# Two mixture-of-experts layers and their attentions on one core: the block table and padding rows made at the end of the stage that routes, and one pass of the shared expert moved from its expert stage into the routing stage before it

## The chip, the cores and the metric

One NeuronCore of one Trainium2 chip runs the whole program in one launch. The metric is the device time of one launch in microseconds (us): 2389.33 us, the median of three runs (2386.40 to 2393.30).

## The reference, cut to what matters

The input x is 16 sequences of 256 tokens of width 128 (4096 tokens, 32 tiles of 128 rows). Six blocks are applied in turn, each as a residual on a layer-normalised x:

```python
x = x + 0.5 * L0_ffn(norm(x))     # full attention inside, then top-1 of 8 experts (relu, 128 -> 512 -> 128)
x = x + L0_attn(norm(x))          # causal attention with ALiBi
x = x + 0.5 * L0_ffn(norm(x))
x = x + 0.5 * L1_ffn(norm(x))     # no attention: top-2 of 8 gated experts plus a shared one
x = x + L1_attn(norm(x))          # banded attention
x = x + 0.5 * L1_ffn(norm(x))
```

The block that the change is about is L1_ffn:

```python
gates = top-2 of softmax(h @ gate_W.T)
routed = sum over e of gates[e] * ((silu(h @ w1_e) * (h @ w3_e)) @ w2_e)
shared = ((silu(h @ w1_s) * (h @ w3_s)) @ w2_s) / 8      # width 512 in all
return 0.5 * shared + 0.5 * routed
```

## The kernel before, in words

The program is a list of stages (`macaron`, L1715), each a block of instruction streams, one for each engine, closed by a clearing of its semaphores and a barrier of all engines (`Phase.close`, L302). The stages are: load; full attention with routing for layer 0; expert stage, layer 0; causal and full attention with routing for layer 0; expert stage, layer 0; **route stage** for layer 1 (`route_phase`, L1338); **first layer-1 expert stage**; banded attention with routing for layer 1; second layer-1 expert stage; final. x stays in SBUF as `c.X`.

**Load** (`load_phase`, L184). SyncE (SP) issues all loads. Its last transfer is the layer-0 weights `w0` (L224), 4096 KB, that nothing waits for there. The first attention stage begins with four small position tables on the same queue (L782); SP waits for them (L825) before it may store the first operand parts (L803).

**Routing.** For each sequence of 256 tokens the class `Route` normalises two tiles into `rows` (L1386 in the route stage), turns them on TensorE (L527), copies them back as `hT` (ScalarE, L536), forms the logits (L545), and picks one or two experts in a chain of some twenty small VectorE operations (`choices` and `take_slots`, L549 to L656, interleaved in the route stage). Counts of tokens for each expert come from five small matmuls (L608 to L612). VectorE's last operation of a sequence casts the slot numbers (`s_idx`, L655); then GpSimd (POOL) writes the rows into DRAM by two indirect DMAs for each choice (L673), so four a sequence for layer 1. `rows` is a ring of three. In the route stage `Front.combine` (L373 to L393) first adds the expert output of the stage before to x and takes its statistics, POOL makes the inverse root (L413, L414), SP writes the normalised rows a second time for the shared expert (`scatter_shared`, L699) and loads the layer-1 weights in 16 pieces of 432 KB (L1356). All engines run the 19 bodies of `run_pipeline` (L259), seven written out and nine in a loop, with sequence i in `combine`, i-1 in the normalisation, i-2 in `choices`, i-3 in `take_slots`.

**Expert stages** (`moe_phase`, L1414). Rows lie in DRAM sorted by expert, each expert's region padded to whole blocks of 128. A block is: load 128 rows (SP, L1593), turn them (TensorE, L1647), copy as `xT` (ScalarE), up matmuls with the expert's weights (L1639), activation (ScalarE; Silu at L1552 for layer 1) and, for layer 1, the product (VectorE, L1530), down matmuls (L1655), copy of the output (VectorE, L1543), and an indirect write to `outs` by token (POOL, L1609). Layer 0 has 32 + 7 = 39 blocks. Layer 1 has 64 + 7 = 71 routed blocks, and ahead of them 32 **shared blocks** (`SHARED_BLOCKS`, L60), which use the shared expert's weights; their rows need no table. For a routed block ScalarE and VectorE stage the weights into `ws` (L1537, L1572), after reading the expert number from the table into registers (`look_up`, L1459).

Each expert stage first makes the **block table**: VectorE copies the running counts into `padrow` (L1494) and computes for each block its row and expert in twelve more operations (L1502 to L1522). SP's `pad()` (L1576) reads eight rows from `padrow` into registers, issues eight DMAs of padding rows (L1583), waits for them and for the table. For layer 0 this stands ahead of the first row load; for layer 1 behind the sixth shared one:

```python
for i in range(-5, blocks):
    if i + 5 == (6 if layer else 0):
        pad()
```

**Banded attention** works through units of two heads; TensorE's next scores (L1159, L1174) wait for VectorE's row maximum (L1025) of the unit before. Between two of these maxima `Front.combine` adds three terms to x, two gated ones (L381) and the shared expert's output (L384), and takes statistics (L388, L393).

## Time and profile before

| what | value |
|---|---|
| median of three runs | 2389.33 us |
| the profiled execution's own time | 2397.99 us |
| its span, first to last instruction | 2396.2 us |
| busy in the span: TensorE (PE) | 1835.7 us, 77% |
| weight loads of TensorE (PEld) | 1375.5 us, 57% |
| VectorE (DVE) | 1369.7 us, 57% |
| ScalarE (ACT) | 1035.2 us, 43% |
| GpSimd (POOL) | 871.6 us, 36% |
| DMA | 199.78 MB, 83 GB/s |

In a row of the timeline stand the start, the time from there to the end of the last of the merged instructions, the engine, the line, the operation, what it writes and reads, and in brackets how long the engine had been idle and what ended that. A float32 matmul has two records. PEclk is TensorE's granted clock as a share of its upper level (2.4 GHz); 0.50 is the lower level (1.2 GHz).

### The profile page before, as it was taken

Reading aid. Unit: us, or ns where it says so; the run is one execution under the profiler, and the core shown is the slowest. Engines: PE = TensorE matmul, PEld = TensorE weight load, DVE = VectorE, ACT = ScalarE, POOL = GpSimd, SP = SyncE. Lnnn points to the kernel's source line nnn. Section 1 sums busy time; section 2 is a strip of 40 time slices with the busy share of each in tenths; the row PEclk is TensorE's granted clock in tenths of the full one; section 3 lists DMA queues with packets and bytes.
Section 4 is the critical chain, followed back from the end, with each engine's and each line's share of the span. In section 5 each row is a group of like instructions: output and inputs, shape, how many; then the busy total and the mean of one; then the engine's idle time right before and its main releaser. Section 6 shows DMA issues by size and latency. Waiting matters only on the chain. (4 is left out here: it accounts for less than half of the span.)

```text
span 2396.2 us, 53971 instructions
## 1 busy us (share of the span) xinstructions
PE 1835.7 (77%) x19288; PEld 1375.5 (57%) x19288; DVE 1369.7 (57%) x4022; ACT 1035.2 (43%) x1914; POOL 871.6 (36%) x1185
## 2 busy tenths in 40 slices
PE   0688784939999887874932499995598887699992
PEld 0345444925555454443921499994254454699991
DVE  2799953226666789963256434442478886334445
ACT  0477662415555667752411124442154444234440
POOL 3354522422222345422446433332234443233330
PEclk9799987959999989987955699997699999799996
DMA  6434311234444333411234211111444441111115
GB/s 214 104 91 113 97 28 44 58 78 110 102 103 102 96 105 88 116 36 38 63 107 123 67 49 50 49 50 45 106 116 121 120 115 38 51 48 48 50 48 148
DMA packets 233168, 199.78 MB, mean 83 GB/s; under 512 B 27323, under 2 KB 208699, under 8 KB 232722
## 3 DMA queue, kind: packets, MB, share of 16 engines
q1 hardware_dynamic: 204626, 158.48, 26.2%
q0 software_dynamic: 15232, 31.62, 4.0%
q10 hardware_dynamic: 13056, 6.29, 0.9%
q8 instruction: 160, 2.62, 0.5%
q14 instruction: 94, 0.77, 0.1%
HBM read 107.52 MB, written 93.08 MB: 84 GB/s over the span
## 5 line engine op out<-in xcount | busy, mean ns | idle before, releaser
L889 ACT ACTIVATE prob<-ps 128x1024 f32<-128x1024 f32 (+2 forms) x512 | 454.4, 888 | 332.6 <-PE ps L1192 330.0
L1025 DVE TENSOR_REDUCE m<-ps 128x4 f32<-128x1024 f32 (+1 forms) x384 | 416.7, 1085 | 153.9 <-PE ps L1174 146.1
L1609 POOL DMA_INDIRECT outs<-y,x_in x284 | 271.6, 956 | 546.4 <-DVE y L1543 545.8
L1639 PE MATMUL ps<-xT,ws 128*128 128x128 f32 x2896 | 361.2, 276 | 0.0
L1639 PEld LDWEIGHTS ps<-xT,ws 128*128 128x128 f32 x2896 | 349.4, 193 | 2.4
L1530 DVE TENSOR_TENSOR hidT<-sg,ps 128x512 f32<-128x512 f32 x206 | 141.5, 687 | 335.2 <-ACT sg L1552 335.2
L1655 PE MATMUL ps<-w,hidT 128*128 (+1 forms) x2272 | 300.3, 275 | 1.2 <-DVE hidT L1530 1.2
L1655 PEld LDWEIGHTS ps<-w,hidT 128*128 128x128 f32 x2272 | 276.0, 192 | 1.7 <-issue 1.6
L1552 ACT ACTIVATE sg<-ps 128x512 f32<-128x512 f32 x206 | 123.0, 597 | 336.8 <-PE ps L1639 336.8
L1174 PE MATMUL ps<-k,q 48*128 48x256 bf16 (+2 forms) x2304 | 194.3, 258 | 90.3 <-DVE m L1025 68.9
L1210 PE MATMUL ps<-prob,v 128*32 128x256 f32 (+4 forms) x4608 | 255.1, 342 | 0.4
L1174 PEld LDWEIGHTS ps<-k,q 48*128 48x128 bf16 (+1 forms) x2304 | 67.8, 96 | 236.1 <-DVE m L1025 113.3
L1192 PE MATMUL ps<-q,k 55*128 55x256 bf16 (+2 forms) x2304 | 189.2, 252 | 12.4 <-DMA q<-mT 5.7
L1023 DVE TENSOR_REDUCE m<-ps 128x2 f32<-128x256 f32 (+1 forms) x256 | 130.5, 552 | 109.9 <-PE ps L1174 109.9
L1210 PEld LDWEIGHTS ps<-prob,v 128*32 128x32 f32 x4608 | 127.1, 112 | 65.2 <-issue 24.6
L1159 PE MATMUL ps<-mask,idb 128*128 128x320 bf16 x512 | 118.5, 315 | 48.0 <-DVE m L1025 36.3
L1543 DVE COPY y<-ps 128x128 f32<-128x128 f32 x284 | 80.9, 285 | 118.3 <-PE ps L1659 116.0
L1647 PE MATMUL ps<-idf,x_in 128*128 128x128 f32 x284 | 79.4, 280 | 79.9 <-DMA x_in<-rows 79.9
L1192 PEld LDWEIGHTS ps<-q,k 55*128 55x128 bf16 x2304 | 84.8, 96 | 96.3 <-issue 63.4
L1639 PE MATMUL ps<-xT,w 128*128 128x128 f32 x1024 | 129.2, 281 | 0.0
L1639 PEld LDWEIGHTS ps<-xT,w 128*128 128x128 f32 x1024 | 123.7, 198 | 0.4 <-ACT xT L1562 0.4
L1157 PE MATMUL ps<-mask,idb 128*128 128x256 bf16 x512 | 102.1, 282 | 25.0 <-DVE m L1023 15.3
(294 smaller groups left out, 2843.3 us busy)
## 6 DMA issues: line engine op xcount, KB each, us to landing
parts<-part SPq DMA_DIRECT2D x128, 192.0 KB
q<-parts SPq DMA_DIRECT2D x128, 192.0 KB, 3.4
k<-parts SPq DMA_DIRECT2D x128, 192.0 KB, 4.4
x_in<-rows SPq DMA_DIRECT2D x284, 66.0 KB, 1.9
parts<-part SPq DMA_DIRECT2D x128, 128.0 KB
parts<-part SPq DMA_DIRECT2D x128, 64.0 KB
w<-in_w SPq DMA_DIRECT2D x16, 432.0 KB, 4.1
A<-outs SPq DMA_DIRECT2D x48, 128.0 KB, 2.7
```

Of the source, the lines that this page charges most:

```text
L889: nc.scalar.activation(prob[:, unit % 4, :, 0:width], second_ps[:, :, 0:width], ACT.Exp, scale=SCALE).then_inc(exp_done.sem, 1)
L1023: ins = nc.vector.reduce_max(m[:, qt, :, u], first_ps[:, :, at:at + kind.keys[qt][1]], AX)
L1025: ins = nc.vector.reduce_max(m[:, :, :, u], first_ps[:, :, 0:kind.first_width].rearrange("p h (t k) -> p t h k", t=2), AX)
L1159: nc.tensor.matmul(ps[:, h, 0:kind.width], c.idb[:, :], c.mask[:, at:at + kind.width], start=True, stop=False)
L1174: ins = nc.tensor.matmul(first_ps[:, h, at:at + count], c.q[half, r, u, qt * P:(qt + 1) * P], c.k[half, r, u, lo:lo + count], start=kind.f ...
L1192: ins = nc.tensor.matmul(second_ps[:, h, at:at + count], c.k[half, r, u, kt * P:(kt + 1) * P], c.q[half, r, u, lo:lo + count], start=kind. ...
L1210: ins = nc.tensor.matmul(pv_ps[32 * h:32 * h + 32, to:to + count], c.v[:, g % VDEEP, kt, 4 * j + h, :], prob[:, (2 * j + h // 2) % 4, h % ...
L1530: nc.vector.tensor_tensor(hidT[:, (i + 1) % 2, :], sg[:, (i + 1) % 2, :], up_ps[(i + 1) % 2][1], ALU.mult).then_inc(hid_done.sem, 1)
L1552: ins = nc.scalar.activation(sg[:, (i + 1) % 2, :], up_ps[(i + 1) % 2][0], ACT.Silu)
L1609: nc.gpsimd.indirect_dma_start(out=c.outs[:, :], out_offset=bass.IndirectOffsetOnAxis(ap=x_in[:, i % TURN, D:D + 1].bitcast(I32), axis=0), ...
L1639: ins = nc.tensor.matmul(up[w][:, f * P:(f + 1) * P], weights[:, f * P:(f + 1) * P], xT[:, (i + 1) % 4, :], start=bool(layer), stop=bool(l ...
L1655: ins = nc.tensor.matmul(y_ps[i % 2], hidT[:, i % 2, f * P:(f + 1) * P], c.w[:, bass.ds(e * stride + (ups * FF + f * D), D)], start=f == 0 ...
```

## The change

Four things are changed. (1) The table and the padding move into a class `Table`, whose VectorE part (`fill`) and SP part (`pad`, `settle`) run at the end of each stage that routes, once the last sequence has its slots; the expert stages begin with their row loads. (2) The shared expert of the first layer-1 expert stage is computed in the route stage, from `hT` as it lies there, 256 tokens at a time: eight up matmuls of 256 columns (two for each 128 of the 512 hidden units), Silu on ScalarE, a product on VectorE (`middle`), eight down matmuls, and an addition straight into x (`add_shared`). The first layer-1 expert stage loses its 32 shared blocks, the route stage its `scatter_shared`, and the banded attention the third term of `combine`; the second layer-1 expert stage keeps its shared blocks. (3) The shared expert's weights (128 x 1536 float32, 768 KB) are loaded in the load stage behind `w0`; the 16 pieces shrink to 384 KB. (4) The route stage is written out without a loop, its ring `rows` is five deep with a semaphore for each place, and its order is new: sequence i in `combine`, i-1 in normalisation, logits, up matmuls and `choices`, i-2 in `middle`, down matmuls and `take_slots`, i-3 in `add_shared` and the scatter.

```diff
-W1_PIECE = (EXPERTS + 1) * W1 // SEQS
+W1_PIECE = EXPERTS * W1 // SEQS
+ROWS_DEEP = 5
...
             sp.dma_start(c.w[:, 0:EXPERTS * W0], t["w0"]).then_inc(c.weights, 16)
+            sp.dma_start(c.w[:, EXPERTS * W1:], t["w1"][:, EXPERTS * W1:]).then_inc(c.shared_weights, 16)
...
+class Table:
+    def fill(self, nc, dve):
+        nc.vector.tensor_copy(c.padrow[:, :], c.run[:, :]).then_inc(self.padrow_ready.sem, 1)
...
+    def pad(self, nc, sp, t):
+        sp.wait_ge(self.padrow_ready.sem, self.padrow_ready.after(0))
...
+        for e in range(EXPERTS):
+            sp.dma_start(self.c.rows[bass.ds(rows[e], P), :], t["pads"][e * P:(e + 1) * P, :]).then_inc(
+                self.padded.sem, 16)
+    def settle(self, sp):
+        sp.wait_ge(self.padded.sem, self.padded.after(0))
...
 def attention_phase(nc, c, t, n, parts):
...
             sp.wait_ge(max_in.sem, max_in.after(items - 1))
+            blocks_of.pad(nc, sp, t)
+            blocks_of.settle(sp)
...
                         take_slots(i - 6, 2, 3, 4)
+            dve.wait_ge(last.slots.sem, last.slots.after(SEQS - 1))
+            blocks_of.fill(nc, dve)
...
 def route_phase(nc, c, t, n):
...
         def _(sp):
+            for i in bodies:
+                f.fetch(nc, sp, i, i % DEEP)
                 if live(i - 1):
+                    piece = slice((i - 1) * W1_PIECE, i * W1_PIECE)
                     sp.dma_start(c.w[:, piece], t["w1"][:, piece]).then_inc(c.weights, 16)
+            blocks_of.pad(nc, sp, t)
+            blocks_of.settle(sp)
...
         def _(pool):
+            for i in bodies:
+                rt.scatter(nc, pool, i - 3, (i - 3) % ROWS_DEEP)
+                f.rsqrt(nc, pool, i)
+                rt.name_rows(nc, pool, i, i % ROWS_DEEP, ROWS_DEEP)
...
+            def normalise(b):
+                dve.wait_ge(f.rs_steps.sem, f.rs_steps.after(b))
+                if b >= ROWS_DEEP:
+                    dve.wait_ge(*rt.sent(b - ROWS_DEEP))
...
+            def middle(b):
+                dve.wait_ge(s_silu.sem, s_silu.after(b))
+                dve.wait_ge(s_up.sem, s_up.after(b))
+                if b >= 1:
+                    dve.wait_ge(s_down.sem, s_down.after(b - 1))
+                nc.vector.tensor_tensor(hid[:, :, :], sg[:, :, :], up_ps[1], ALU.mult).then_inc(s_hid.sem, 1)
+            def add_shared(b):
+                dve.wait_ge(s_down.sem, s_down.after(b))
+                x = c.X[:, 2 * b:2 * b + 2, :]
+                nc.vector.scalar_tensor_tensor(x, y_ps.rearrange("p (k d) -> p k d", k=2), 0.25 / EXPERTS, x, ALU.mult,
+                                               ALU.add).then_inc(s_added.sem, 1)
+            for i in bodies:
+                if live(i - 1):
+                    normalise(i - 1)
+                if live(i - 2):
+                    middle(i - 2)
+                f.combine(nc, dve, i, i % DEEP)
+                if live(i - 3):
+                    add_shared(i - 3)
                 for part in range(rt.choice_parts):
+                    rt.choices(nc, dve, i - 1, (i - 1) % ROWS_DEEP, logit_ps, part)
+                    rt.take_slots(nc, dve, i - 2, (i - 2) % ROWS_DEEP, count_ps, part)
+            dve.wait_ge(rt.slots.sem, rt.slots.after(SEQS - 1))
+            blocks_of.fill(nc, dve)
...
         def _(act):
+            for i in bodies:
+                rt.take_hT(nc, act, i - 1, hT_ps)
+                rt.double(nc, act, i - 1, (i - 1) % ROWS_DEEP)
+                if live(i - 1):
+                    act.wait_ge(s_up.sem, s_up.after(i - 1, 1))
...
+                    nc.scalar.activation(sg[:, :, :], up_ps[0], ACT.Silu).then_inc(s_silu.sem, 1)
+                rt.gate_exp(nc, act, i - 1, (i - 1) % ROWS_DEEP)
...
         def _(pe):
+            pe.wait_ge(c.shared_weights, 16)
+            for i in bodies:
+                b = i - 1
+                if live(b):
+                    rt.transpose(nc, pe, b, b % ROWS_DEEP, hT_ps)
+                    rt.logits(nc, pe, b, logit_ps)
+                    if b >= 1:
+                        pe.wait_ge(s_hid.sem, s_hid.after(b - 1))
+                    for w in range(2):
+                        for m in range(CHUNKS):
+                            ins = nc.tensor.matmul(up_ps[w][:, m, :], c.w[:, at + w * FF + m * P:at + w * FF + (m + 1) * P],
+                                                   rt.hT[:, :], start=True, stop=True)
+                        ins.then_inc(s_up.sem, 1)
+                b = i - 2
+                if live(b):
+                    pe.wait_ge(s_hid.sem, s_hid.after(b))
...
+                    for k in range(2):
+                        for m in range(CHUNKS):
+                            ins = nc.tensor.matmul(y_ps[:, k * D:(k + 1) * D], hid[:, m, k * P:(k + 1) * P],
...
+                b = i - 1
+                if live(b):
+                    rt.counts(nc, pe, b, b % ROWS_DEEP, count_ps)
...
-                  lambda n: moe_phase(nc, c, t, n, 1),
-                  lambda n: attention_phase(nc, c, t, n, [("band", 3, 1)]),
-                  lambda n: moe_phase(nc, c, t, n, 1),
+                  lambda n: moe_phase(nc, c, t, n, 1, 0),
+                  lambda n: attention_phase(nc, c, t, n, [("band", 2, 1)]),
+                  lambda n: moe_phase(nc, c, t, n, 1, TILES),
```

## Rows read from the trace of the kernel before

**Rows 1.** Busy time of route stage, banded attention, shared blocks: clock, DMA share, GB/s last.

```profile
1214.60:1352.40 137.80, 32.08 (x176) 22.81 (x176) 80.18 (x544) 14.45 (x48) 82.06 (x112) 0.50 0.40 114
...
1658.10:2056.10 398.00, 296.25 (x3680) 163.83 (x3680) 269.34 (x992) 157.89 (x321) 150.61 (x192) 0.87 0.38 98
...
1360.00:1440.00 80.00, 80.00 (x718) 80.00 (x718) 25.14 (x57) 21.88 (x57) 26.81 (x28) 1.00 0.20 51
```

**Rows 2.** Timeline, TensorE, two neighbouring shared blocks: their first up matmuls.

```profile
1404.10 1.95 PE L1639 MATMUL ps<-xT,w 128*128 128x128 f32 x16
...
1406.88 1.95 PE L1639 MATMUL ps<-xT,w 128*128 128x128 f32 x16
```

**Rows 3.** Timeline of the route stage, some instructions of its last bodies.

```profile
1322.11 0.42 DVE L373 SCALAR_TENSOR_TENSOR X<-y_in,X 128x256 f32 x1
...
1323.32 0.25 DVE L393 BATCH_NORM_AGGREGATE mv<-stats 128x2 f32<-128x6 f32 x2 [0.15 <-DVE stats L388]
...
1329.06 0.60 DVE L1386 TENSOR_SCALAR rows<-X,mv,rs 128x128 f32<-128x128 f32 x2 [1.00 <-DMA rows<-rows,s_idx]
...
1331.93 0.17 DVE L566 COPY l<-ps 128x16 f32<-128x16 f32 x1 [2.27 <-PE ps L545]
...
1332.56 0.96 POOL L673 DMA_INDIRECT rows<-rows,s_idx  x1 [0.30 <-issue]
...
1335.18 0.17 DVE L593 TENSOR_TENSOR both<-best,next 128x16 bf16<-128x16 bf16 x1
```

**Rows 4.** Normalisations of the route stage: durations in ns, first and last start.

```profile
L1386 DVE TENSOR_SCALAR rows<-X,mv,rs x32: 338/343/348, 1219.9 to 1329.3; 128x128 f32 x18, 128x128 f32<-128x128 f32 x14
```

**Rows 5.** Prices: product of an expert block (durations in ns, first and last start).

```profile
L1530 DVE TENSOR_TENSOR hidT<-sg,ps x206: 686/686/689, 1359.6 to 2347.2; 128x512 f32<-128x512 f32 x103
```

**Rows 6.** One exponential; projections of 256 columns at full, half clock; their durations (ns).

```profile
355.37 1.02 ACT L889 ACTIVATE prob<-ps 128x1024 f32<-128x1024 f32 x1 [0.49 <-PE ps L1192]
...
711.60 1.13 PE L1262 MATMUL ps<-nT,wqkv 128*128 128x256 f32 x4
...
1674.45 2.07 PE L1262 MATMUL ps<-nT,wqkv 128*128 128x256 f32 x4 [0.47 <-ACT nT L923]
...
L1262 PE MATMUL ps<-nT,wqkv x256: 379/379/796, 39.4 to 1959.6; 128*128 128x256 f32 x128
```

**Rows 7.** Timeline, from the route stage's last scatter into the expert stage.

```profile
1343.92 0.95 POOL L673 DMA_INDIRECT rows<-rows,s_idx  x1 [0.30 <-issue]
...
1352.43 2.74 SPq L1593 DMA_DIRECT2D x_in<-rows  x6
...
1355.15 3.78 PE L1639 MATMUL ps<-xT,w 128*128 128x128 f32 x16
...
1355.59 1.28 ACT L1552 ACT_TABLE_LOAD   x1
```

**Rows 8.** Timeline, from layer 0's last scatter into its expert stage.

```profile
374.49 0.96 POOL L673 DMA_INDIRECT rows<-rows_0a,s_idx_0a  x1 [0.30 <-issue]
...
380.82 0.17 DVE L1494 CAST padrow<-run 128x8 int32<-128x8 f32 x1 [8.26 <-PEq L305]
...
381.98 5.70 SPq L1583 DMA_DIRECT2D rows<-in_pads  x8
...
390.40 8.19 SPq L1593 DMA_DIRECT2D x_in<-rows  x8
...
394.72 0.61 PE L1631 MATMUL ps<-pick,b0u 128*128 128x512 bf16 x1 [0.72 <-ACT xT L1564]
```

**Rows 9.** Timeline, banded attention: third term added, and TensorE's wait behind it.

```profile
1864.22 0.42 DVE L384 SCALAR_TENSOR_TENSOR X<-A,X 128x256 f32<-128x256 f32 x1
...
1866.21 0.45 PE L1159 MATMUL ps<-mask,idb 128*128 128x320 bf16 x2 [1.27 <-DVE m L1025]
```

**Rows 10.** DMA issues from 30 to 56 us: KB each, median us to landing.

```profile
w<-in_w SPq DMA_DIRECT2D x1, 4096.0 KB, 13.0
```

**Rows 11.** SP's waits from 30 to 60 us: total, times, longest.

```profile
SPq L803 <- DMA k<-in_kpos: 4.1, 1, 4.1
```

More of the change, by code:

```diff
@@ L58 @@
 HALF = P // 2
[L60 to L61 removed]
+ROUTED_BLOCKS = tuple((n + 1) * TILES + EXPERTS - 1 for n in range(2))
 BIG = 1.0e30
@@ L763, in attention_phase @@
         consts = ph.count("consts", 16)
+        last = runs[-1].rt
+        blocks_of = Table(ph, c, last.layer)
         block = ctx.enter_context(nc.Block())
@@ L878, in _ @@
             rt = routed(items - 1)
-            pool.wait_ge(rt.scattered.sem, rt.scattered.after(SEQS - 1))
+            for b in range(SEQS - rt.deep, SEQS):
+                pool.wait_ge(*rt.sent(b))
         @block.scalar
@@ L1419, in moe_phase @@
+def moe_phase(nc, c, t, n, layer, shared):
     E = EXPERTS
-    shared, blocks = SHARED_BLOCKS[layer], BLOCKS[layer]
+    blocks = shared + ROUTED_BLOCKS[layer]
     stride = W1 if layer else W0
@@ L1424, in moe_phase @@
         ph = Phase(nc, ctx, n)
-        cnt = ph.sb("cnt", [P, E])
-        over = ph.sb("over", [P, E, TILES])
-        nblk, ends = ph.sb("nblk", [P, E]), ph.sb("ends", [P, E])
-        tri = ph.sb("tri8", [P, E, E])
-        nr = blocks - shared
-        ge, gen = ph.sb("ge", [P, nr, E]), ph.sb("gen", [P, nr, E])
-        which, start = ph.sb("which", [P, nr]), ph.sb("start", [P, nr])
-        row = ph.sb("row", [P, nr])
         x_in = ph.sb("x_in", [P, TURN, ROW])
@@ L1463, in look_up @@
             count = min(LOOK, blocks - b)
-            eng.wait_ge(table_ready.sem, table_ready.after(0))
             _, values = nc.values_load_multi_w_load_instructions(
-                c.table[0:1, 1, b:b + count], engines=[engine], min_val=0, max_val=E - 1 + layer,
+                c.table[0:1, 1, b - shared:b - shared + count], engines=[engine], min_val=0, max_val=E - 1 + layer,
                 skip_runtime_bounds_check_because="the table holds experts only")
@@ L1575, in _ @@
         def _(sp):
-            def pad():
-                sp.wait_ge(padrow_ready.sem, padrow_ready.after(0))
-                _, rows = nc.values_load_multi_w_load_instructions(
-                    c.padrow[0:1, 0:E], engines=[mybir.EngineType.SP], min_val=0, max_val=SPARE - P,
-                    skip_runtime_bounds_check_because="a region's last free slot lies before the spare blocks")
-                for e in range(E):
-                    sp.dma_start(c.rows[bass.ds(rows[e], P), :], t["pads"][e * P:(e + 1) * P, :]).then_inc(padded.sem, 16)
-                sp.wait_ge(padded.sem, padded.after(0))
-                sp.wait_ge(c.prefilled, 32)
-                sp.wait_ge(table_ready.sem, table_ready.after(0))
             def load(b):
```

204 lines of the change are left out of this document (92 added, 112 removed).

## The prediction

> **What bounds the kernel now.** I read the busy times by stage first, then the timeline of each stage that the change touches, then the seams between stages. The two layer-1 expert stages are bound by TensorE: from one shared block to the next pass 1406.88 - 1404.10 = 2.78 us [rows 2], filled by 25 records (16 up, 1 transpose, 8 down), 0.111 us each, without a gap. The route stage is the opposite. TensorE is busy 32.1 of 137.8 us at the lower clock level, ScalarE 14.5, VectorE 80.2, POOL 82.1 [rows 1], and its sequences follow each other at (1329.3 - 1219.9) / 15 = 7.3 us [rows 4]. What holds them is a ring: a normalisation waits 1.00 us for the scatter of an earlier sequence to land [rows 3], and a scatter takes POOL 0.96 + 0.30 = 1.26 us [rows 3], four a sequence. So a stage full of idle TensorE stands ahead of one that has nothing else to spend. At the seams no engine works: between POOL's last scatter and the expert stage's first row load lie 7.6 us [rows 7], and layer 0 adds its padding before that load [rows 8].
>
> **The change part by part.** The profiled execution took 2398.0 us, its span 2396.2; the median of the runs is 2389.3, 0.36% less. I add the terms to the execution and carry the same sum to the median. A measurement of this kernel can tell about 0.3%, some 7 us, from no change.
>
> *Expert stage, 32 shared blocks fewer.* 32 x 2.78 = -89.0 us. Routed blocks stay as they are, and the stage loses whole blocks, so no cover is needed for this term.
>
> *Route stage, its period.* VectorE's list for a sequence becomes: normalisation 0.60 [rows 3], `middle` 1.2, `combine` 1323.57 - 1322.11 = 1.46, `add_shared` 0.42, choices and slots from 1331.93 to 1335.35 = 3.42 [rows 3]. `middle` is not in the trace; its width is 1024 from PSUM, the 512-wide product takes 0.686 [rows 5], a 256-wide addition 0.42 [rows 3], so 0.27 for each further 256 gives 1.2. (`add_shared` I price as that addition.) Sum 7.1 us. TensorE's loop runs from the end of a normalisation: to the logits 2.27 us at the lower level [rows 3], between 1.1 and 2.3 at the upper, of which I take 1.5, as two of its three steps are TensorE's; then 16 up records of 256 columns and 16 down ones; then the next `middle`, which may only start when `down` is done and stands right behind the next normalisation. The pitch of a 256-column record is (1.13 - 0.38) / 3 = 0.25 us at full clock and (2.07 - 0.80) / 3 = 0.42 at half [rows 6], so 4.0 us up, and 16 x 0.111 = 1.8 down. With 0.2 for handing over (an estimate) the loop is 7.5 us. POOL needs 82.1 / 16 = 5.1 us busy [rows 1] and four gaps of 0.3 between scatters, 6.3 in all, and now sends sequence i-3 before it roots sequence i. The normalisation's wait for a landing goes, since the ring is five deep; what is late next is `down`. So I take 7.5 us for 7.3: 15 x 0.2 = +3 us, between -3 (VectorE's 7.1) and +19 (8.6, below). Behind `middle`, should it wait, stand `combine`, the choices and with them POOL's scatters; behind TensorE's wait for `hid` the counts. SP loses 16 row writes here and issues smaller weight pieces, hidden as before. ScalarE's 0.9 us a sequence [rows 1] grows by Silu, 1.02 as an exponential of the same width [rows 6], and by two table loads, since Silu and Exp now alternate: 1.28 each [rows 7], 4.5 us of 7.5, hidden as long as its order does not hold up `hT`.
>
> The Trainium skill (ScalarE: Activation LUTs, What ACT_TABLE_LOAD costs) speaks against this alternation: each switch is a load of about 1283 ns and a drain of about 1380 more. The row agrees with the load; no run here shows the drain. By the Trainium skill's figures ScalarE would need 0.9 + 1.02 + 2 x 2.66 = 7.2 us, an estimate still below the loop, so that the sum would be the same unless its order matters (a rival, below).
>
> *Route stage, its start.* The clock there stands at the lower level [rows 1], and the first sequences' matmuls meet it: 16 x (0.42 - 0.25) = 2.7 and the slower logits 0.8, some +4 us, between 0 and +8.
>
> *Route stage, its end.* Now 1355.15 - 1329.06 = 26.1 us pass from the last normalisation to the next stage's first up matmul [rows 3, 7]. After, counted from there: 0.6 + 7.5 = 8.1 until `middle` of the last sequence may start, 1.2, 0.4, about half of the 3.42 for slots alone, 1.8; slots done at 11.5, the last addition at 11.9. Then `padrow`, 381.98 - 380.82 = 1.2 to SP's first padding DMA, 5.7 to issue eight [rows 8]: 18.8. VectorE's table and POOL's four scatters are done before that. Landing and barrier as now from the last scatter, 1352.43 - 1344.87 = 7.6 [rows 7]: 26.4. The expert stage then starts with routed blocks, so a table read and staged weights come first: layer 0 has such a start, 394.72 - 390.40 = 4.3 [rows 8], and some 0.5 ahead of it. 31.2 in place of 26.1: +5 us, between +2 and +9.
>
> *Layer-0 expert stages, two of them.* From the last slots (8.26 before 380.82, so 372.56) to the first up matmul pass 22.2 us [rows 8]. After: 1.3 to the first padding DMA, which now runs beside the scatters, 5.7, then 380.82 - 375.45 = 5.4 for landing and barrier, 4.8 for the load to the matmul: 17.2. 2 x -5.0 = -10 us, between -4 and -14. SP has nothing behind the new wait but the barrier. At the end of the banded attention the padding takes the place of four scatters as the last to land, and the shared blocks covered it before: 0, between -1 and +3.
>
> *Banded attention, third term.* One addition of 0.42 us and its wait leave a stretch of VectorE work behind which TensorE waits 1.27 us [rows 9]; 16 x 0.46 with the gap, -7 us, between 0 (another wait takes over) and -9.
>
> *Load.* 768 KB more go in behind `w0`, which takes 13.0 us for 4096 KB [rows 10], and the position tables behind them: SP waits 4.1 us for those with the first parts ready [rows 11]. At most 768 / 4096 x 13.0 = +2.4; without the fixed part +2. Bounds 0 and +2.4.
>
> Sum: -89 + 3 + 4 + 5 - 10 - 7 + 2 = -92 us. The execution would take 2306, the median 2297.
>
> **The rivals.** *The clock of the route stage does not hold.* The banded attention, whose TensorE is busy 296 of 398 us, was granted 0.87 [rows 1]; the new route stage has about 6.3 busy of 7.5, a like share. At 0.87 the loop's 7.3 us of chain become 8.4 and the period 8.6: 16 x 1.1 = +18, median 2315. For it speaks that each `middle` leaves TensorE idle over a microsecond; against, that between its gaps the work is as dense as in the shared blocks, granted 1.00 [rows 1]. *ScalarE's table loads come onto the path.* If each stays behind its function's wait and costs twice the row, 2.6: half of `up` at 3.5, load, Silu, load, Exp end at 9.9 after the normalisation, and the next `hT` is due at 8.2, so 16 x 1.7 = +27, median 2324. Against it: in the row the load runs ahead of the Silu that TensorE still owes data [rows 7]. The Trainium skill's 2.66 for each switch (ScalarE: Activation LUTs, What ACT_TABLE_LOAD costs) would make it 2326, an estimate. *Slower than before: TensorE at the lower level through the whole route stage.* It has that clock there now [rows 1], and the shared matmuls then are the bound: 2.3 + 16 x 0.42 + 16 x 0.22 + 0.2 = 12.8 us a sequence by the half-clock row [rows 6], 16 x 5.3 = +84, less the 4 of the start: 2377. With 0.50 for each wide record, twice the full-clock one, 14.1: 16 x 6.6 - 4 = +102, median 2399, slower by 0.4%. The point from which it decides is 13.5 us a sequence (92 + 4 = 16 x 6). Against it: TensorE would then have hardly a gap, and the shared blocks, which have none, were granted 1.00 [rows 1]. *The small gains fail.* Layer 0 yields 4, the band 0: median 2310. That the expert stage does not shrink at all is excluded, since its blocks have no gap between them that the removed ones filled.
>
> **How the numbers follow.** Forecast 2297 with a chance of 0.68; clock at 0.87, 0.14; small gains fail, 0.10; table loads, 0.04; lower clock throughout, 0.04, of which half counts as slower and half as within 0.3%, as its two prices lie on both sides. The bounds of the terms reach down to -89 - 3 + 0 + 2 - 14 - 9 - 1 = -114, 2275, if all fall together; I go to 2280. Upward the clock at 0.87 and the failing small gains together make 2297 + 18 + 13 = 2328, and the table loads lie below that. Range 2280 to 2330. Faster by over 0.3%: 0.96; within: 0.02; slower: 0.02.
>
> **What would show it.** Right: 71 blocks at 2.78 us in the first layer-1 expert stage, a route stage with normalisations 7 to 8 us apart, its clock near 1.0 after the first sequences, VectorE's `middle` waiting for `down` by little or nothing, padding DMAs issued beside the scatters, and a layer-0 stage whose first matmul comes some 17 us after the last slots. Wrong: a granted clock of 0.5 to 0.9 in the route stage; VectorE idle ahead of `middle` on Silu; ScalarE's `hT` behind a table load; a TensorE wait of the same length in the banded attention at another unit; first parts stored at the same time as before.

## The result, and the profile after

The changed kernel took 2279.5 us (median of 4 runs, 2276.1 to 2286.6) where the kernel before took 2391.3 beside it (2386.4 to 2394.7): a ratio of 0.954, 95% interval 0.951 to 0.957, 111.8 us less. The forecast was 92 us less, 2297 us; its range began at 2280.0, half a microsecond above the median that came, though the sum of its own lower bounds reached down to 2275. The profiled execution took 2276.1 us, its span 2274.2.

Cut at the same events in both traces (SP's first DMA of a stage, VectorE's first and last cast of slots in a stage that routes), the two spans differ by 122.0 us:

| stretch | before | after | difference | forecast |
|---|---|---|---|---|
| up to the first slots of attention 1 | 142.54 | 145.51 | +3.0 | +2 |
| attention 1, first to last slots | 229.85 | 222.98 | -6.9 | 0 |
| seam, last slots to first block load | 18.01 | 10.79 | -7.2 | -5 |
| expert stage 1, up to the first slots of attention 2 | 476.36 | 477.95 | +1.6 | 0 |
| attention 2, first to last slots | 232.68 | 228.09 | -4.6 | 0 |
| seam | 17.64 | 10.63 | -7.0 | -5 |
| expert stage 2 | 97.54 | 98.32 | +0.8 | 0 |
| route stage, first fetch to first block load | 137.81 | 136.25 | -1.6 | +10 |
| expert stage 3 (first of layer 1) | 305.65 | 215.80 | -89.9 | -87 |
| banded attention | 398.04 | 389.28 | -8.8 | -7 |
| the rest | 340.08 | 338.60 | -1.5 | 0 |

(The forecast's +5 for the route stage's end runs to the first up matmul; its last 2 us stand here with expert stage 3.) The stretches that the change touches, with +2.0 for the load, make -112.4 us, beside 111.8 by the medians. That the spans are 122 us apart comes mostly from the two attention stages, 11.5 us for work that was not touched (experiment 9).

The busy times by stage, columns as in [rows 1]; first the route stage in three stretches (up to 1285 us), then a stretch of expert stage 3:

```profile
1194.30:1204.00 9.70, 3.27 (x10) 2.64 (x11) 4.14 (x21) 1.97 (x3) 2.27 (x6) 0.50 0.48 133
1204.00:1214.00 10.00, 9.53 (x45) 7.90 (x45) 6.54 (x40) 6.52 (x8) 1.14 (x3) 0.83 0.49 142
1214.00:1285.00 71.00, 66.25 (x450) 59.08 (x449) 63.10 (x365) 45.42 (x62) 52.37 (x71) 1.00 0.43 119
...
1340.00:1420.00 80.00, 80.00 (x716) 80.00 (x716) 34.84 (x86) 36.45 (x86) 26.82 (x28) 1.00 0.17 46
```

The reader should see the clock (third number from the end). In [rows 1] the whole route stage stood at 0.50; now the level rises once the shared expert's matmuls have begun, and stays at 1.00 while TensorE is busy 66.25 of 71 us. The expert stage is as full as before, 80.00 of 80 us, with 71 blocks in place of 103.

One turn of the route stage's loop, from the timeline (start, duration, engine, line, operation):

```profile
1250.14 1.22 DVE L1466 TENSOR_TENSOR s_hid<-s_sg,ps 128x1024 f32<-128x1024 f32 x1 [0.29 <-PE ps L1524]
...
1251.42 3.72 PE L1514 MATMUL ps<-hT,w 128*128 128x256 f32 x16
1251.44 1.28 ACT L1498 ACT_TABLE_LOAD   x1 [0.33 <-DVE s_hid L1466]
...
1253.45 1.02 ACT L1498 ACTIVATE s_sg<-ps 128x1024 f32<-128x1024 f32 x1 [0.73 <-PE ps L1514]
...
1254.49 1.28 ACT L598 ACT_TABLE_LOAD   x1
...
1254.98 1.95 PE L1524 MATMUL ps<-w,s_hid 128*128 128x128 f32 x16
...
1255.79 0.21 ACT L598 ACTIVATE ex<-ex 128x16 f32<-128x16 f32 x1
...
1256.09 0.60 DVE L1456 TENSOR_SCALAR rows<-X,mv,rs 128x128 f32<-128x128 f32 x2
...
1257.06 1.22 DVE L1466 TENSOR_TENSOR s_hid<-s_sg,ps 128x1024 f32<-128x1024 f32 x1 [0.37 <-PE ps L1524]
...
1257.78 0.61 PE L541 MATMUL ps<-gw,hT 128*128 128x8 f32 x4 [0.47 <-ACT hT L532]
```

From one product to the next pass 1257.06 - 1250.14 = 6.92 us: product 1.22, up 1254.98 - 1251.42 = 3.56 to the first down matmul, down and the hand-overs 2.1. VectorE waits only 0.3 to 0.4 us in these turns, for `down`. The normalisation of the next sequence runs beside this loop. So do its logits, but only just: they end about when the product does, and TensorE goes on to the next up pass (1258.34) at once. The first table load ends 0.73 us before Silu's input has come. The second delays the exponential, whose input VectorE had ready at 1253.58, by 1.28 us; nothing in the turn waits for that. Against [rows 4], by source line with first and last start:

```profile
L1456 DVE TENSOR_SCALAR rows<-X,mv,rs x32: 339/342/347, 1199.5 to 1304.8; 128x128 f32<-128x128 f32 x32
```

105.3 us from first to last in place of 109.4. The end of the route stage, against [rows 3, 7], from the timeline:

```profile
1304.54 0.60 DVE L1456 TENSOR_SCALAR rows<-X,mv,rs 128x128 f32<-128x128 f32 x2
...
1315.54 0.17 DVE L651 CAST s_idx<-slot 128x4 int32<-128x4 f32 x1
...
1317.65 5.92 SPq L760 DMA_DIRECT2D rows<-in_pads  x8
...
1330.52 4.83 SPq L1647 DMA_DIRECT2D x_in<-rows  x5
...
1334.93 1.41 PE L1693 MATMUL ps<-xT,ws 128*128 128x128 f32 x5 [1.03 <-ACT ws L1638]
```

30.4 us from the last normalisation to the first up matmul, 26.1 before. The first layer-0 seam, against [rows 8]:

```profile
368.49 0.17 DVE L651 CAST s_idx_0a<-slot_0a 128x2 int32<-128x2 f32 x1
...
369.92 5.71 SPq L760 DMA_DIRECT2D rows<-in_pads  x8
...
379.28 4.86 SPq L1647 DMA_DIRECT2D x_in<-rows  x5
...
383.63 0.61 PE L1685 MATMUL ps<-pick,b0u 128*128 128x512 bf16 x1 [0.72 <-ACT xT L1630]
```

From the end of the last slots (368.66) to the first up matmul pass 15.0 us, 22.2 before: the padding is issued while the last scatters are still on their way. SP's wait ahead of the first parts, against [rows 11], and TensorE's wait behind `combine` in the banded attention, in two neighbouring sequences, against [rows 9]:

```profile
SPq L871 <- DMA k<-in_kpos: 5.5, 1, 5.5
```

```profile
1766.45 0.45 PE L1232 MATMUL ps<-mask,idb 128*128 128x320 bf16 x2 [0.81 <-DVE m L1096]
...
1785.90 0.44 PE L1232 MATMUL ps<-mask,idb 128*128 128x320 bf16 x2 [0.82 <-DVE m L1096]
```

The wait for positions is 1.4 us longer than 4.1, and the first parts are stored at 53.01 us in place of 50.97. In the banded attention the wait is 0.81 us in place of 1.27, and the sequences follow each other at 19.45 us, 19.95 before.

### The profile page after: what moved, and what is told of

The parts are those of the page before. It is cut to its first block and busy times, and to the rows that moved or that the text cites. A ratio compares the mean times of both kernels' runs of the same rounds, so it can differ in the third digit from the quotient of the medians.

```text
span 2274.2 us, 52597 instructions
## 1 busy us (share of the span) xinstructions
PE 1814.3 (80%) x19000; PEld 1352.3 (59%) x19000; DVE 1355.1 (60%) x3970; ACT 1067.8 (47%) x1898; POOL 842.3 (37%) x1153
## 3 DMA queue, kind: packets, MB, share of 16 engines
q1 hardware_dynamic: 191458, 152.12, 26.1%
## 5 line engine op out<-in xcount | busy, mean ns | idle before, releaser
L1662 POOL DMA_INDIRECT outs<-y,x_in x252 | 241.4, 958 | 478.1 <-DVE y L1609 477.5
L1596 DVE TENSOR_TENSOR hidT<-sg,ps 128x512 f32<-128x512 f32 x174 | 119.7, 688 | 296.8 <-ACT sg L1618 296.8
L1709 PE MATMUL ps<-w,hidT 128*128 (+1 forms) x2016 | 266.7, 276 | 1.2 <-DVE hidT L1596 1.2
L1247 PE MATMUL ps<-k,q 48*128 48x256 bf16 (+2 forms) x2304 | 194.1, 258 | 89.9 <-DVE m L1096 67.4
L1709 PEld LDWEIGHTS ps<-w,hidT 128*128 128x128 f32 x2016 | 245.3, 192 | 1.7 <-issue 1.6
L1618 ACT ACTIVATE sg<-ps 128x512 f32<-128x512 f32 x174 | 103.9, 597 | 273.5 <-PE ps L1693 273.5
L1609 DVE COPY y<-ps 128x128 f32<-128x128 f32 x252 | 72.2, 287 | 119.9 <-PE ps L1713 117.6
L1701 PE MATMUL ps<-idf,x_in 128*128 128x128 f32 x252 | 70.9, 282 | 64.5 <-DMA x_in<-rows 64.5
L1603 DVE COPY ws<-w 128x512 f32 x220 | 92.0, 420 | 41.6 <-issue 31.1
L1623 ACT ACTIVATE hidT<-ps 128x512 f32<-128x512 f32 x78 | 46.6, 597 | 98.8 <-PE ps L1693 98.8
```

Source lines behind the costliest of these rows:

```text
L1247: ins = nc.tensor.matmul(first_ps[:, h, at:at + count], c.q[half, r, u, qt * P:(qt + 1) * P], c.k[half, r, u, lo:lo + count], start=kind.f ...
L1596: nc.vector.tensor_tensor(hidT[:, (i + 1) % 2, :], sg[:, (i + 1) % 2, :], up_ps[(i + 1) % 2][1], ALU.mult).then_inc(hid_done.sem, 1)
L1618: ins = nc.scalar.activation(sg[:, (i + 1) % 2, :], up_ps[(i + 1) % 2][0], ACT.Silu)
L1662: nc.gpsimd.indirect_dma_start(out=c.outs[:, :], out_offset=bass.IndirectOffsetOnAxis(ap=x_in[:, i % TURN, D:D + 1].bitcast(I32), axis=0), ...
L1709: ins = nc.tensor.matmul(y_ps[i % 2], hidT[:, i % 2, f * P:(f + 1) * P], c.w[:, bass.ds(e * stride + (ups * FF + f * D), D)], start=f == 0 ...
```

## The experiments

**1. Table and padding alone, in the kernel before.**

```diff
# kernel before
+            blocks_of.pad(nc, sp, t); blocks_of.settle(sp)     (end of SP's lists, stages that route)
+            blocks_of.fill(nc, dve)                            (end of VectorE's lists)
-            pad()  ...  table.begin() ...                      (expert stages)
```

> The kernel before with one part of the change: the block table and the padding rows made at the end of the four stages that route, and nothing else. Theory A (each part acts in the seam where it stands): the two layer-0 seams shorten by what they shortened by in the changed kernel, from 22.2 us between the last slots and the first up matmul to 15.0 us each, 14.4 us in all; the two layer-1 seams give nothing, since 15.0 us lay between the last slots and the first block load with the padding rows there (after) as without them (before), and since shared blocks hid the padding in the kernel before. Sum 2391 - 14 = 2377 us, ratio 0.994. The forecast's own size, 5 us a seam, would give 2381. Rival B (the seams shortened only because of what else changed ahead of them): 2391 us, ratio 1.000, and 22 us in the layer-0 seams.

Measured: 2375.7 us against 2388.0, ratio 0.995 (0.993 to 0.997), 12.4 us less. The seams from last slots to first load are 10.74 and 10.63 us, as in the changed kernel. SP, first seam (its last slots are cast at 366.87):

```profile
368.30 5.62 SPq L764 DMA_DIRECT2D rows<-in_pads  x8
377.61 2.66 SPq L1609 DMA_DIRECT2D x_in<-rows  x3
```

The route stage takes 137.38 us, as before (137.81), the seam behind the banded attention 15.4 (14.7 before). Theory A holds.

**2. Table and padding put back, in the changed kernel.**

```diff
# changed kernel, expert stages
+            blocks_of.fill(nc, dve)                 (start of VectorE's list)
+                if i + 5 == (6 if shared else 0):
+                    blocks_of.pad(nc, sp, t)
+                    blocks_of.settle(sp)
```

> The changed kernel with the block table and the padding rows put back to the start of the expert stages. Theory A: the two layer-0 seams take their 14.4 us back, and the first layer-1 expert stage, which has no shared blocks left to hide the padding rows, pays some 7 us more; the second layer-1 expert stage hides them again behind its shared blocks, 0 to -1 us. Sum 2279.5 + 21 = 2300 us (2293 if the third seam pays nothing). Rival B (the move of table and padding is worth nothing by itself): 2279.5 us.

Measured: 2296.7 us, ratio to before 0.962 (0.959 to 0.964), 17 us more than the changed kernel. The layer-0 seams are 17.68 and 17.64 us again; the route stage up to the first block load is 143.13, 6.9 more; the seam behind the banded attention 14.65, 0.8 less. The route stage's end, from the timeline:

```profile
1333.82 0.17 DVE L651 CAST s_idx<-slot 128x4 int32<-128x4 f32 x1
...
1348.12 5.86 SPq L761 DMA_DIRECT2D rows<-in_pads  x8
1356.37 5.92 SPq L1640 DMA_DIRECT2D x_in<-rows  x6
```

Without shared blocks ahead of them, the padding rows stand between scatter and load. Theory A holds, with 6.9 + 7.0 + 6.9 - 0.8 = 20.0 us in the stages. The move is thus worth 12 us to the kernel before and 17 to the changed one by the medians, 14 and 20 by the stages: the two parts of the change help each other by the third seam.

**3. The shared expert put back into its expert stage.**

```diff
# changed kernel, route stage
-                    middle(i - 2)  ...  add_shared(i - 3)  ...  Silu  ...  up and down matmuls
+                rt.scatter_shared(nc, sp, i - 2, (i - 2) % ROWS_DEEP)
# calls
-                  lambda n: moe_phase(nc, c, t, n, 1, 0),
+                  lambda n: moe_phase(nc, c, t, n, 1, TILES),
-                  lambda n: attention_phase(nc, c, t, n, [("band", 2, 1)]),
+                  lambda n: attention_phase(nc, c, t, n, [("band", 3, 1)]),
```

> The changed kernel with the shared expert of the first layer-1 stage put back into that expert stage: 32 shared blocks there, three terms in the band stage, the shared rows scattered in the route stage; the route stage keeps its new order, its unrolled loop and its five-deep ring. Theory A: the shared blocks cost 89.9 us again and the band stage's third term 8, and the route stage's period falls from 6.9 to the 6.3 us of GpSimd's own list (four scatters at 1.27, two operations of rsqrt 0.97 and their gaps, the copy of names 0.2), 10 us: 2279.5 + 89.9 + 8 - 10 = 2367 us. Rival B (ring and order give nothing, the period goes back to the 7.3 us of before): 2384 us. Rival C (VectorE's list without the shared expert's two operations sets the period, about 5.2 us): 2350 us.

Measured: 2363.9 us, ratio 0.990 (0.987 to 0.992). Expert stage 305.36 us again, banded attention 397.31, route stage 128.32. That is 7.9 us less than with the shared expert and 9.1 less than in run 1, whose route stage has the old loop: ring, order and the written-out loop are together worth 9.1 us, and the shared expert costs 7.9 of them. The total fits theory A; its period does not: VectorE's first turns take 6.25 to 6.35 us, the later ones 6.80, not 6.3. GpSimd's turns are 6.80 from the start (first scatters at 1219.60, 1226.41 and 1233.21 us); VectorE runs ahead at first and then waits 0.46 us a turn for GpSimd's inverse root. GpSimd in one of the later turns, from the timeline, VectorE's wait in it, and the busy times of the middle of the stage:

```profile
1260.40 1.11 POOL L669 DMA_INDIRECT rows<-rows,s_idx  x1 [0.57 <-issue]
1261.81 0.96 POOL L669 DMA_INDIRECT rows<-rows,s_idx  x1 [0.30 <-issue]
1263.07 0.96 POOL L669 DMA_INDIRECT rows<-rows,s_idx  x1 [0.30 <-issue]
1264.34 0.96 POOL L669 DMA_INDIRECT rows<-rows,s_idx  x1 [0.31 <-issue]
1265.33 0.24 POOL L404 TENSOR_SCALAR rs<-mv 128x2 f32<-128x2 f32 x1
1265.65 0.72 POOL L405 TENSOR_TENSOR rs<-rs,mhalf 128x2 f32<-128x2 f32 x1
1266.44 0.19 POOL L681 COPY rows<-token 128x16 int32<-128x16 int32 x1
1267.20 1.11 POOL L669 DMA_INDIRECT rows<-rows,s_idx  x1 [0.57 <-issue]
```

```profile
1266.41 0.60 DVE L1459 TENSOR_SCALAR rows<-X,mv,rs 128x128 f32<-128x128 f32 x2 [0.46 <-POOL rs L405]
```

```profile
1235.00:1285.00 50.00, 14.30 (x79) 10.16 (x78) 35.72 (x256) 6.54 (x22) 37.77 (x52) 0.50 0.46 143
```

GpSimd's list fills the 6.80 us without a wait on another engine; the page calls it busy 37.8 of 50 us because the gaps of 0.30 and 0.57 us around the issues don't count. And TensorE, with the shared matmuls gone, is back at the lower clock level.

**4. The third term in the banded attention again.**

```diff
# changed kernel
-[("band", 2, 1)]
+[("band", 3, 1)]     (third fetch: the first term's rows; third factor: 0.0)
```

> The changed kernel with a third term in the band stage again: a third fetch of two blocks for each sequence (the first term's rows once more) and a third multiply-add on VectorE, with a factor of zero. Theory A (the band stage fell by 8.8 us because VectorE's list is 0.4 to 0.5 us shorter for each sequence): period 19.45 to 19.95 us, sum 2279.5 + 8 = 2287.5 us. Rival B (the band stage's gain came from elsewhere, such as the shared rows' place in memory or a later clock): no change, 2279.5 us, period 19.45.

Measured: 2285.7 us, ratio 0.957 (0.955 to 0.960), 6 us more than the changed kernel's median. The stage, from SP's first DMA to the next stage's first load (two rows of its timeline), takes 397.71 us in place of 389.28, its period 19.95:

```profile
1547.01 0.35 SPq L850 DMA_DIRECT2D q<-in_qpos  x1
...
1944.72 1.33 SPq L1647 DMA_DIRECT2D x_in<-rows  x3
```

So 8.4 of the stage's 8.8 us are the third term, its fetch and its addition together. The five profiles with three terms show 397.3 to 398.5 us for the stage, the nine with two 386.4 to 390.3. TensorE's wait behind `combine` is 1.28 us again. Theory A holds.

**5. Two hidden buffers in the route stage.**

```diff
# changed kernel
-        hid = ph.sb("s_hid", [P, CHUNKS, 2 * P])
+        hid = ph.sb("s_hid", [P, 2, CHUNKS, 2 * P])
-                    dve.wait_ge(s_down.sem, s_down.after(b - 1))
+                    dve.wait_ge(s_down.sem, s_down.after(b - 2))
```

> The changed kernel with two buffers for the shared expert's hidden rows in the route stage, so that the product of sequence i no longer waits for the down matmuls of sequence i-1. Theory A (the period of 6.9 us is the loop product 1.22, up 3.72, down 1.95, product): the loop breaks, VectorE's list of 6.55 us sets the period, 0.37 x 16 = 6 us less, 2273.5 us. Rival B (TensorE's own order is as long: transposes 0.42, ScalarE's copy and hand-overs 1.0, logits 0.6, up 3.5, down 1.9 = 7 us less overlap): the period stays at 6.9 and the time at 2279.5 us, and VectorE waits at another place.

Measured: 2271.2 us, ratio 0.950 (0.948 to 0.952); route stage 132.64 us, 3.6 less. Period 6.81: neither theory's number. The loop breaks, as A says, but two other lists come before VectorE's 6.55 us. GpSimd's shows the spacing of experiment 3, 1262.80 - 1255.99 = 6.81:

```profile
1255.99 1.09 POOL L669 DMA_INDIRECT rows<-rows,s_idx  x1 [0.53 <-issue]
...
1262.80 1.09 POOL L669 DMA_INDIRECT rows<-rows,s_idx  x1 [0.53 <-issue]
```

And TensorE's own order is as long, as rival B says, only shorter than its 6.9:

```profile
1251.80 3.70 PE L1514 MATMUL ps<-hT,w 128*128 128x256 f32 x16
1255.34 1.95 PE L1524 MATMUL ps<-w,s_hid 128*128 128x128 f32 x16
...
1258.14 0.61 PE L541 MATMUL ps<-gw,hT 128*128 128x8 f32 x4 [0.47 <-ACT hT L532]
1258.61 3.70 PE L1514 MATMUL ps<-hT,w 128*128 128x256 f32 x16
```

Up 3.54, down 1.78, counts 0.13, transposes and ScalarE's copy 0.89, logits 0.47: 6.81 us, with no wait but the one for that copy. VectorE's only wait between 1240 and 1290 us (total, times, longest) tells which of the two holds the period:

```profile
DVE l L562 <- PE ps L541: 2.1, 7, 0.3
```

It waits for TensorE's logits, and not for GpSimd's inverse root as in experiment 3. TensorE also keeps its 6.81 from the third up pass on, while GpSimd's first turns take 6.77 to 6.79. So TensorE's list sets the period, and GpSimd's is full some hundredths behind it.

**6. No table switching.**

```diff
# changed kernel
-                    nc.scalar.activation(sg[:, :, :], up_ps[0], ACT.Silu)
+                    nc.scalar.activation(sg[:, :, :], up_ps[0], ACT.Copy)
```

> The changed kernel with a plain copy in the route stage where Silu stands, so that ScalarE never switches tables there. Left out is the shared expert's Silu (the gate half goes into the product as it is). Theory A (both table loads, 1.28 us each for a sequence, end before the input of the operation they precede is there): period 6.9 us as before, 2279.5 us. Rival B (a load lies on the chain that sets the period): VectorE's list of 6.55 us remains, 6 us less, 2273.5 us, and VectorE's wait ahead of the product is gone.

This kernel leaves out the shared expert's Silu: its gate half goes into the product as it is. Measured: 2277.6 us, ratio 0.953 (0.951 to 0.956); TensorE's period 6.92 as before, route stage 135.51 us (136.25, and 135.71 in experiment 9). ScalarE is busy 13 us in 50 in place of 32, and nothing else moves. Theory A holds for the period, though of the two loads only Silu's ends before the input is there.

**7. A ring of three.**

```diff
# changed kernel
-ROWS_DEEP = 5
+ROWS_DEEP = 3
```

> The changed kernel with a ring of three rows buffers in place of five in the route stage. Theory A: in GpSimd's list the copy of names of sequence i then waits for the scatter of sequence i-3, issued just ahead of it, to land: four scatters 5.2, landing 2.4, rsqrt 1.1, names 0.2 = 8.9 us for each sequence in place of 6.9, 16 x 2 = 32 us more, 2311 us. Rival B (the ring's depth is not what the new loop lives on, since normalising waits for TensorE's chain in any case): 2279.5 us, period 6.9.

Measured: 2290.5 us, ratio 0.958 (0.956 to 0.960), 11 us more than the changed kernel; route stage 153.46 us, 17.2 more (the two attention stages, untouched, took 6.8 us less here than in the first profile); periods from 7.3 to 10.1. GpSimd's copy of names waits for landings; one of them, in its timeline:

```profile
1284.98 0.19 POOL L681 COPY rows<-token 128x16 int32<-128x16 int32 x1 [2.28 <-DMA rows<-rows,s_idx]
```

The mechanism is A's, its size half of what I gave: 12 of these copies wait, by 0.38 to 2.82 us and 18.2 us in all, since a landing runs partly under rsqrt.

**8. Down matmuls ahead of the logits, late weights.**

```diff
# changed kernel, two hidden buffers, TensorE
                     rt.transpose(nc, pe, b, ...)
+                    down matmuls of b = i - 3
                     rt.logits(nc, pe, b, logit_ps)
                     up matmuls
-                    down matmuls of b = i - 2
# VectorE, still behind combine(i)
-                    add_shared(i - 3)
+                    add_shared(i - 4)
```

(and the shared expert's weights are loaded in expert stage 2.)

> The changed kernel with two edits that are meant to gain. In the route stage two hidden buffers, and on TensorE the down matmuls of sequence i-3 between the transposes and the logits of sequence i-1, so that they cover ScalarE's copy of the transposed rows. And the shared expert's weights loaded in the second expert stage in place of the load stage. Theory A: the period falls to VectorE's list, 6.55 us, 0.37 x 16 = 6 us less, and the load stage gives back the 2.0 us by which it grew: 2271.5 us. Rival B (VectorE's list is not what is left; TensorE's chain through the product and the next up matmuls sets it): period 6.9, 2 us less, 2277.5 us. Rival C (the late load delays block loads of the second expert stage): that stage 2 us longer, 2279.5 or 2273.5 us.

Measured: 2320.4 us, ratio 0.972 (0.970 to 0.973), 41 us more than the changed kernel: none of the three. The period is 10.7 us. From its timeline:

```profile
1262.73 0.39 DVE L1471 SCALAR_TENSOR_TENSOR X<-ps,X 128x256 f32<-128x256 f32 x1
...
1263.26 3.75 PE L1515 MATMUL ps<-w,s_hid 128*128 128x128 f32 x16 [2.23 <-DVE X L1471]
...
1267.70 0.17 DVE L561 COPY l<-ps 128x16 f32<-128x16 f32 x1 [4.59 <-PE ps L540]
```

I had made a ring: `down` waits 2.23 us for the output bank that VectorE empties (L1471) only behind product and combine; the logits stand behind `down`; VectorE's choices wait 4.59 us for them. With these gaps TensorE's clock was granted at 0.83 between 1236 and 1286 us, and the 16 down records take 3.75 us in place of 1.95.

**9. The changed kernel once more, beside the next three.**

> The changed kernel itself, beside the next two on the same chip. Expected by every theory: 2279.5 us, a period of 6.92 us in the route stage, first fetch to first block load 136.3 us; in the attention stages, whose code is the same in all kernels here, the time of a stage may differ by 3 to 7 us from one profiled execution to the next, as in the ten profiles so far.

Measured: 2278.1 us against 2389.6, ratio 0.952 (0.950 to 0.954); route stage 135.71. Of the same code, attention 2 took 232.7 us from first to last slots here, 228.1 in the first profile, 232.7 in that of the kernel before, and 222.1 in experiment 7. A stretch of that stage here and in experiment 7, columns as above:

```profile
870.00:1062.00 192.00, 154.18 (x1776) 92.52 (x1772) 166.78 (x386) 129.82 (x185) 86.17 (x146) 0.93 0.33 84
```

```profile
870.00:1062.00 192.00, 151.82 (x1841) 89.60 (x1841) 167.38 (x393) 134.67 (x192) 88.20 (x149) 0.98 0.32 84
```

The faster one was granted more clock (0.98 against 0.93) and had issued more of its matmuls by 1062 us (1841 against 1776). A sequence takes 17.11 us or, now and then, 18 to 20. Up to 10 us of such a stage thus differ from execution to execution of the same code, the longer time with the lower clock; whether the clock or the slow sequences come first, no run here shows.

**10. Two hidden buffers and late weights.**

```diff
# experiment 5's edit, and
-            sp.dma_start(c.w[:, EXPERTS * W1:], t["w1"][:, EXPERTS * W1:]).then_inc(c.shared_weights, 16)   (load stage)
+                    if n == 3 and i == 10:      (expert stage 2, behind a block load; the same DMA)
```

> The changed kernel with two hidden buffers in the route stage and the shared expert's weights loaded in the second expert stage. Theory A (GpSimd's own list, four scatters, rsqrt, names and the gaps around them, is 6.80 us and sets the period once the hidden buffer no longer does, as in the runs with two buffers and with the shared expert put back): period 6.80, route stage 132.6 us, load stage 2.0 us shorter: 2279.5 - 3.6 - 2 = 2274 us. Rival B (the 8 us between the medians of the run with two buffers and of the changed kernel are real and come from elsewhere too): 2269 us. Rival C (the late load delays block loads of the second expert stage): 2276 us.

Measured: 2272.7 us, ratio 0.951 (0.949 to 0.953), beside the changed kernel's 0.952 (0.950 to 0.954): the totals do not separate the two. The stages do: route stage 133.37 us against 135.71, period 6.81, first parts stored at 50.87 us against 53.04; expert stage 2 takes 98.38 against 97.62 (and 98.32 in the first profile, with the early load). So theory A's sizes hold, and C's delay is not seen. The list behind the 6.81 us is TensorE's as in experiment 5: VectorE waits for its logits again, and not for GpSimd.

**11. Experiment 8 with its ring cut.**

```diff
# experiment 8, VectorE
-                    add_shared(i - 4)           (behind combine)
+                    add_shared(i - 3)           (behind the choices)
```

> The slow version of before (down matmuls of sequence i-3 between the transposes and the logits) with one edit: the addition of the shared expert's output stands at the end of VectorE's list in place of behind the combine of the next sequence. Theory A (the 10.7 us period of the slow version was a ring: the down matmuls waited for the output bank that VectorE emptied only after the product and the combine, the logits stood behind them on TensorE, VectorE's choices waited for the logits): the ring is broken, GpSimd's list of 6.80 us sets the period, TensorE back at full clock, 2274 us. Rival B (down ahead of the logits is slow in itself, as it delays the logits by 1.9 us in every sequence): period 6.8 + 1.9 = 8.7 us, 2304 us.

Measured: 2273.1 us, ratio 0.951 (0.949 to 0.953); route stage 135.63 us, period 6.96, clock 1.00. The ring was the cause. The 6.80 of theory A is not reached; by the waits VectorE still stands 0.4 us ahead of the logits in each sequence.

**12. The lower clock in experiment 3's route stage.**

```diff
# experiment 3, TensorE, behind the logits
+                    8 matmuls as the shared expert's up, 8 as its down, on hT; nobody reads them
```

> The kernel with the shared expert put back into the expert stage (2364 us), in which TensorE was granted half its clock through the whole route stage, and in addition the shared expert's matmuls in the route stage on the transposed rows, with results that nobody reads. Theory A (GpSimd's list of 6.80 us sets the period there, whatever the clock): clock 1.00 in the middle of the stage, transposes 0.42 in place of 0.69, logits 0.61 in place of 1.02, VectorE's wait for the logits gone from 1.14, and yet a period of 6.80 us and 2364 us. Rival B (VectorE's waits for TensorE at half clock are on the chain that sets the period): period 0.5 to 0.7 us shorter, 8 to 11 us less, 2354 us. Rival C (TensorE with these matmuls in order, 6.4 us and its wait for ScalarE, sets it): period 6.9 us, 2366 us.

Measured: 2373.5 us, ratio 0.993 (0.991 to 0.995), above all three and 9.6 more than in experiment 3; route stage 134.04 us, 5.7 more. The middle of the stage, and two up passes from TensorE's timeline:

```profile
1236.00:1286.00 50.00, 46.21 (x317) 41.24 (x316) 34.02 (x244) 7.01 (x23) 37.62 (x52) 1.00 0.50 140
```

```profile
1264.64 3.70 PE L1506 MATMUL ps<-hT,w 128*128 128x256 f32 x16
...
1271.45 3.70 PE L1506 MATMUL ps<-hT,w 128*128 128x256 f32 x16
```

The clock is 1.00, transposes take 0.42 and logits 0.61 us, and the period is 6.81 where it was 6.80. But this does not show A's mechanism. TensorE with the added matmuls has the list of experiment 5 and keeps 6.81 us from its second up pass on; VectorE waits for its logits and no longer for GpSimd, and GpSimd's first scatter of a sequence is released by VectorE's slots. That is C's mechanism with 6.81 for its 6.9. A's "wait for the logits gone" failed too (1.65 us: the counts and the next transposes now stand behind the added matmuls). So the run shows what raises the clock, and not what a raised clock alone would give. The 5.7 us lie at the ends: 3.3 up to the first slots, 3.3 from there to the last, where the first turns take 6.84 in place of 6.25 to 6.35 and the last one 4.45 in place of 2.76, and 0.9 less behind them. The other 3.9 us by the medians are not located.

## Why the prediction was right and where it was wrong

*Shared blocks: right.* 32 x 2.78 = -89 forecast; the stage lost 89.9, though its first up matmul comes 4.4 us behind its first load in place of 2.7, and gets 89.6 back in experiment 3.

*Route stage's period: wrong, 7.5 against 6.92.* The term that failed is the pitch of a 256-column record, "0.25 us at full clock": 16 such records took 3.72 us, (3.72 - 0.38) / 15 = 0.223, so up is 3.56 and not 4.0. With that alone the forecast's own loop comes to 7.1. The loop was also drawn wrong: it does not run "from the end of a normalisation" over the logits, but is product, up, down, product, 1.22 + 3.56 + 2.1. Experiment 5 opens it and finds TensorE's list, which does hold the logits, 0.11 us behind at 6.81. GpSimd's list was mis-sized as well: "6.3 in all" is 6.80. Its busy part is the 5.1 us that I took, but its gaps are 1.66 us in a turn of experiment 3 and not four of 0.3, since 0.57 stand ahead of the first scatter and some 0.2 around rsqrt and the names. VectorE's list, 6.92 less its wait of 0.37, is 6.55 and not 7.1. So the loop and three engines stand within 0.4 us of each other, and this is why no single edit of experiments 5, 6, 10 and 11 gains over 4 us in the stage.

*What the route stage paid: right in kind, too much in size.* The expert's work there costs 7.9 us (136.25 against 128.32). Up to the first slots it is 3.0 us against the +4 of the forecast's start; the end grew by 4.3 against +5. But ring, order and written-out loop give 9.1 us, which the forecast credited only as the end of one wait. The stage came out at -1.6 up to the first load, not +10, and this is the larger part of the 20 us that the forecast lacked; 15 x 0.58 = 8.7 us of it are the period.

*Layer-0 seams: right in kind, -7.1 against -5 each.* The mis-sized term is "5.4 for landing and barrier": from the last padding issue (375.63) to the load (379.28) pass 3.65 us; from the load to the matmul it is 4.35 in place of 4.8. The 5.4 was the span from the last scatter to VectorE's first operation of the next stage, and why that is longer no run parts.

*Third term and load: right.* -8.8 against -7, of which experiment 4 gives 8.4 to the term, and TensorE's wait fell by the 0.46 us that the forecast took; +2.0 against +2, given back in experiment 10. At the end of the banded attention 0.8 us more against 0.

*The rivals.* The clock held: 1.00 between 1214 and 1285 us. It held because of the shared matmuls; without them it stands at 0.50 (experiment 3), with matmuls that nobody reads at 1.00 (experiment 12). The higher level cannot have shortened the period below GpSimd's list, which at 0.50 in experiment 3 already runs its 6.80 us without a wait on another engine; experiment 12 cannot tell more, since its added matmuls set the period themselves. Table loads: experiment 6 excludes them. The load of 1.28 us ends at 1255.77, the exponential starts at 1255.79; the load starts 0.02 us after the end of Silu (1254.47). So a switch takes 1.32 us from one function to the next. The Trainium skill (ScalarE: Activation LUTs, What ACT_TABLE_LOAD costs) counts a drain of some 1380 ns on top of 1283; the load agrees, and on the drain the measured 1.32 us decide. The small gains did not fail.

By stretches of the table: -11.6 from the route stage, -4.2 from the seams, -2.9 from expert stage 3, -1.8 from the banded attention, 20.5 us beyond the forecast's 92, beside 111.8 - 92 = 19.8 by the medians. All four differences lie on one side, so none hid another.

## What to carry to other kernels

Work moved from a stage that is full on one engine into one where that engine idles costs there what it adds to the longest list or loop, here 7.9 us for the 89.9 saved: list every engine's work there with the gaps around its issues, since a queue that issues DMAs can be full at 75% busy. When several lists are within 0.4 us of each other, equal periods do not tell which one binds: see which engine waits for which. When a loop is drawn for a period, follow each wait to its buffer: what is behind a double buffer or a neighbouring sequence is beside the loop, not in it, and an addition that frees a bank, put one place too late, made a ring worth 41 us. Setup that only needs the last slots belongs beside the last scatters; it matters most where no other work covers it any longer.

## What the runs showed of the hardware

A 256-column fp32 record took 0.223 us in a dense run of 16 at a clock of 1.00, less than the 0.25 read off a group of four. A switch of ScalarE's tables took 1.28 us and 0.04 us of gaps. An indirect scatter from GpSimd kept the engine 0.96 us, 1.11 for the first behind a copy, with 0.30 and 0.57 us ahead of them that count as idle. The granted clock was 0.50 in a stage whose TensorE was busy 14.3 of 50 us and 1.00 where it was busy 46.2. And the same attention code took 222.1 us in one execution and 232.7 in another, with a granted clock of 0.98 and 0.93 in the stretch of experiment 9.
